# Longer lags and more buffers in the edge stages of a graph kernel, zeros in PSUM written by ScalarE

## The diff under test

Attention: the stages on each engine get longer lags (the spread queries at 2, the scores at 3, the adding at 4 on PE, 5 on GpSimd), `near` has six buffers instead of three, and PE's order in a step changes.

```diff
-        near = s.sb("near", [P, 3, U, P])
+        near = s.sb("near", [P, 6, U, P])
...
-                after(sync, place_ready, g - 3)
                 if g >= 4:
+                    sync.wait_ge(place_ready, g - 3)
...
-                straight_pipeline(groups, [(0, load_records), (1, load_window)])
+                straight_pipeline(groups, [(0, load_records), (2, load_window)])
...
-                straight_pipeline(groups, [(0, gather_sorted), (2, add_window)])
+                straight_pipeline(groups, [(1, gather_sorted), (5, add_window)])
...
-                after(dve, summed, g - 2)
-                dve.tensor_tensor(near[:, g % 3, :, :], w["iota_f"][:, :].unsqueeze(1).to_broadcast([P, U, P]),
+                after(dve, summed, g - 5)
+                dve.tensor_tensor(near[:, g % 6, :, :], w["iota_f"][:, :].unsqueeze(1).to_broadcast([P, U, P]),
...
-                straight_pipeline(groups, [(1, score_edges), (0, find_near), (1, weigh_values)])
+                straight_pipeline(groups, [(3, score_edges), (0, find_near), (3, weigh_values)])
...
-                straight_pipeline(groups, [(1, window_exponentials), (2, copy_window), (0, copy_turned)])
+                straight_pipeline(groups, [(1, copy_turned), (3, window_exponentials), (4, copy_window)])
...
-                straight_pipeline(groups, [(2, add_window), (1, spread_queries), (0, turn_near)])
+                straight_pipeline(groups, [(2, spread_queries), (1, turn_near), (4, add_window)])
```

```diff
-        send = s.sb("send", [P, 2, U], I32)
-        recv = s.sb("recv", [P, 2, U], I32)
+        send = s.sb("send", [P, 4, U], I32)
+        recv = s.sb("recv", [P, 4, U], I32)
         recv_row = s.sb("recv_row", [P, 2, U, P], I32)
-        y = s.sb("y", [P, 2, U, 4])
-        h3_parts = s.sb("h3_parts", [P, 2, U * P])
+        y = s.sb("y", [P, 4, U, 4])
+        h3_parts = s.sb("h3_parts", [P, 3, U * P])
...
-        ps_w = [s.ps(f"ps_w{n}", [P, 4 * MUL]) for n in range(2)]
+        ps_w = [s.ps(f"ps_w{n}", [P, 4 * MUL]) for n in range(4)]
...
+            def load_indices(g):
+                n = g % 4
+                after(sync, to_y_ready, g - 3)
+                after(sync, dot_ready, U * (g - 3))
+                if g >= 4:
+                    for u in range(U):
+                        sync.wait_ge(gathered[U * (g % 2) + u], 16 * (g // 2 - 1))
+                sync.dma_start(send[:, n, :], dram["src_col"][g, :, :]).then_inc(idx_in[n], 16)
+                sync.dma_start(recv[:, n, :], dram["dst_col"][g, :, :]).then_inc(idx_in[n], 16)
+                sync.dma_start(y[:, n, :, :].rearrange("p u k -> p (u k)"), dram["y"][g, :, :]).then_inc(idx_in[n], 16)
+
+            def load_parts(g):
+                n = g % 3
+                after(sync, weighed, U * (g - 2))
+                sync.dma_start(h3_parts[:, n, :], dram["parts"][g, :, :]).then_inc(parts_in[n], 16)
+
+            if windowed:
+                straight_pipeline(groups, [(0, load_indices), (1, load_parts)])
+            else:
...
+            def gather_ahead(k):
+                g, u, n = k // U, k % U, k % G2
+                if u == 0:
+                    indices_in(pool, g)
+                after(pool, prods_ready, k - G2 + 1)
+                pool.indirect_dma_start(node[:, n, :, :].rearrange("p m c -> p (m c)"), None, dram["s_tab"],
+                                        bass.IndirectOffsetOnAxis(ap=send[:, g % 4, u:u + 1], axis=0)).then_inc(gathered[n], 16)
...
-                software_pipeline(pool, tiles, G2, [(0, gather), (G2, add_to_window)])
-                pool.wait_ge(scattered, 16 * tiles // U)
+                straight_pipeline(tiles, [(0, gather_ahead), (G2, add_to_window)])
...
+            def products_ahead(k):
+                j, n = k % 2, k % G2
+                dve.wait_ge(weighed, k + 1)
+                after(dve, summed, k - 1)
+                wts = ps_w[k % 4][:, :].rearrange("p (w c) -> p w c", c=MUL)
...
-            receivers_stage = receivers if windowed else shared_receivers
-            software_pipeline(dve, tiles, G2, [(3, receivers_stage), (5, dots), (6, products)])
+                straight_pipeline(tiles, [(3, receivers_ahead), (5, dots_ahead), (6, products_ahead)])
...
+            def clear(b):
+                for half in range(2):
+                    act.copy(ps_m[b][:, half * D:(half + 1) * D], w["zero"][:, :]).then_inc(cleared, 1)
...
+                if g + 2 < groups:
+                    act.wait_ge(sums_ready, 2 * (g + 1))
+                    clear(b)
...
-                software_pipeline(act, tiles, G2, [(4, first_dot), (7, copy_group)])
+                for b in range(2):
+                    clear(b)
+                straight_pipeline(tiles, [(4, first_dot_ahead), (7, copy_group)])
...
-            def add_up_window(i, slot):
-
-                b, u, j = slot // U, slot % U, slot % 2
-                g = 2 * i + b
-                k = G2 * i + slot
+            def weigh_ahead(k):
+                g, u = k // U, k % U
                 if u == 0:
-                    after(pe, sums_ready, 2 * (g - 1))
-                    for half in range(2):
-
-                        pe.matmul(ps_m[b][:, half * D:(half + 1) * D], w["zero"][:, 0:P], w["zero"][:, :],
-                                  start=True, stop=False, skip_group_check=True)
+                    pe.wait_ge(parts_in[g % 3], 16 * (g // 3) + 16)
+                after(pe, prods_ready, k - 3)
+                parts = h3_parts[:, g % 3, u * P:(u + 1) * P].bitcast(F32R)
+                pe.matmul(ps_w[k % 4][:, :], parts, w["mlp4_hi"][:, :], start=True, stop=False)
+                pe.matmul(ps_w[k % 4][:, :], parts, w["mlp4_lo"][:, :], start=False, stop=True).then_inc(weighed, 1)
+
+            def add_up_window(k):
+                g, u, j = k // U, k % U, k % 2
+                b = g % 2
+                if u == 0:
+                    pe.wait_ge(cleared, 2 * (g + 1))
                     pe.wait_ge(to_y_ready, g + 1)
-                offset = pe.value_load(w["offset"][0:1, bass.ds(k, 1)], min_val=0, max_val=P - SPAN)
+                offset = pe.value_load(w["offset"][0:1, k:k + 1], min_val=0, max_val=P - SPAN)
                 pe.wait_ge(prods_ready, k + 1)
+
...
-            add_up_stage = add_up_window if windowed else add_up
-            software_pipeline(pe, tiles, G2, [(6, weigh), (7, add_up_stage)])
+            if windowed:
+                straight_pipeline(tiles, [(5, weigh_ahead), (7, add_up_window)])
```

```diff
-                    after(sync, multiplied, t - 3)
+                    after(sync, totT_ready, 2 * (t - 3))
...
+            def copy_blocks(i, n):
+                t = 4 * i + n
+                act.wait_ge(tot_in[n], 16 * (i + 1))
+                after(act, multiplied, t - 1)
+                by_block = tot[:, n, :].rearrange("p (r k) -> p k r", k=8)
+                for half in range(2):
+                    act.copy(totT[:, n % 2, half * D:(half + 1) * D].rearrange("p (k r) -> p k r", k=4),
+                             by_block[:, half * 4:(half + 1) * 4, :]).then_inc(totT_ready, 1)
+
+            software_pipeline(act, tiles, 4, [(0, copy_blocks if windowed else copy_turned)])
 
         def tensor_program(pe, windowed):
...
                 t = 4 * i + n
-                if windowed:
-
-                    pe.wait_ge(tot_in[n], 16 * (i + 1))
-                    by_block = tot[:, n, :].rearrange("p (r k) -> p k r", k=8)
-                else:
-                    pe.wait_ge(totT_ready, 2 * (t + 1))
-                    by_block = totT[:, n % 2, :].rearrange("p (k r) -> p k r", k=8)
+                pe.wait_ge(totT_ready, 2 * (t + 1))
+                by_block = totT[:, n % 2, :].rearrange("p (k r) -> p k r", k=8)
```

More of the change, by code:

```diff
@@ L893, in turn_near @@
                 for u in range(U):
-                    last = pe.transpose(ps_turned[g % 2][:, u * P:(u + 1) * P], near[:, g % 3, u, :], w["ident"][:, :])
+                    last = pe.transpose(ps_turned[g % 2][:, u * P:(u + 1) * P], near[:, g % 6, u, :], w["ident"][:, :])
                 last.then_inc(turned, 1)
@@ L908, in add_window @@
                 for u in range(U):
-                    last = pe.matmul(ps_window[g % 2], near[:, g % 3, u, :], m[:, g % 2, u, :],
+                    last = pe.matmul(ps_window[g % 2], near[:, g % 6, u, :], m[:, g % 2, u, :],
                                      start=(u == 0), stop=(u == U - 1))
@@ L1166, in build_messages @@
     tiles = n_edges // P
+    groups = tiles // U
     G2 = 2 * U
@@ L1193, in build_messages @@
         sums = s.sb("sums", [P, 2, MW])
-        ps_w = [s.ps(f"ps_w{n}", [P, 4 * MUL]) for n in range(2)]
+        ps_w = [s.ps(f"ps_w{n}", [P, 4 * MUL]) for n in range(4)]
         ps_m = [s.ps(f"ps_m{n}", [P, MW]) for n in range(2)]
-        idx_in = [s.sem(f"idx_in{b}") for b in range(2)]
-        parts_in = [s.sem(f"parts_in{b}") for b in range(2)]
+        idx_in = [s.sem(f"idx_in{n}") for n in range(4)]
```

(76 more changed lines are left out.)

18 lines of the change are left out of this document (7 added, 11 removed).

## What the kernel has to compute

```python
h = relu(layernorm(x))                       # 6250 nodes x 512
# layer 0: attention over 100000 edges; receivers = src, senders = dst (sorted)
K, Q, V = h @ Wk + bk, h @ Wq + bq, h @ Wv + bv        # 8 heads of 32
att = exp(sum(Q[receivers] * K[senders], -1) / sqrt(32))
att = att / segment_sum(att, receivers)[receivers]
agg = zeros.at[receivers].add(att * V[senders])
x = x + h + relu(relu(relu(agg) @ Wa + ba) @ Wf + bf)
# layer 1: messages over the same edges; sender = src, receiver = dst
x0, x1 = lin(relu(layernorm(x)))             # 128 and 128 x 3 channels a node
w1, w2, w3, w4 = split(mlp(edge_attr_8) @ W_mlp4)      # 4 x 128 an edge
p1 = w1 * s0 * y0;  p2 = w2 * s0 * y1;  p3 = w3 * s1 * y0;  p4 = w4 * (s1 . y1) / sqrt(3)
msg = segment_sum([p1, p4, p2, p3], receiver)          # 1024 values a node
out = x + relu(...) + lin(msg) / 10
```

## Baseline

| what | before |
|---|---|
| time, median of 3 | 6845.49 us (6837.68 to 6847.69) |
| profiled execution, time and span | 6848.34 us, 6846.8 us |
| PE, DVE, ACT, POOL busy | 65%, 50%, 22%, 41% of the span |
| mean granted clock of PE | 0.817 |
| weight loads (PEld) of the output, L1564 | 335 ns each |
| weight loads of the messages, L1445 | 250 ns each |
| ScalarE's copies of a group's sums, L1384 | 2 a group, 1120 ns each |
| zeros by PE, L1439, 4000 to 6600 us of the span | 2 a group, 385 ns each |
| gather of a tile's rows, issue to landing | 3.7 us |

### Profiler output for the unedited kernel

One profiled execution on the slowest core, in us unless ns is written; L12 is line 12 of the kernel. 1 busy time (PEld: TensorE's weight loads), 2 busy tenths in 40 slices (PEclk: granted clock), 3 DMA queues, 4 the chain that ended last, 5 costly groups with the idle time before them and its releaser, 6 DMA issues. The chain is left out here.

```text
span 6846.8 us, 89664 instructions
## 1 busy us (share of the span) xinstructions
PE 4483.7 (65%) x21160; PEld 3697.5 (54%) x21161; DVE 3448.2 (50%) x7379; ACT 1524.3 (22%) x3205; POOL 2840.4 (41%) x2761
## 2 busy tenths in 40 slices
PE   0019877306666666666669877777777777777769
PEld 0018544204444444444449766666666666666669
DVE  8987222104444444444448755555555555555542
ACT  0003566301111111111116422222222222222220
POOL 0017777774444444444430133333333333333320
PEclk9999999757777777777779977777777777777789
DMA  1029333105555555555542355555555555555555
GB/s 37 0 71 316 111 99 101 53 1 131 129 128 130 131 128 128 131 129 129 129 108 81 99 131 130 131 133 131 133 131 130 131 134 133 131 130 134 134 139 195
DMA packets 496686, 823.02 MB, mean 120 GB/s; under 512 B 192737, under 2 KB 280994, under 8 KB 496518
## 3 DMA queue, kind: packets, MB, share of 16 engines
q0 software_dynamic: 206976, 541.27, 34.1%
q1 hardware_dynamic: 288038, 279.08, 13.1%
q10 hardware_dynamic: 1504, 0.76, 0.0%
HBM read 553.75 MB, written 267.05 MB: 120 GB/s over the span
## 5 line engine op out<-in xcount | busy, mean ns | idle before, releaser
L1252 POOL DMA_INDIRECT ms_node<-s_tab,ms_send x784 | 846.7, 1080 | 2017.3 <-DMA ms_y<-in_y 1829.6
L1445 PE MATMUL ms_ps_m<-ms_near_y,ms_prods 128*128 128x96 f32 x6272 | 1105.9, 336 | 714.9 <-DVE ms_prods L1356 714.8
L1445 PEld LDWEIGHTS ms_ps_m<-ms_near_y,ms_prods 128*128 128x128 f32 x6272 | 1092.1, 250 | 885.8 <-issue 803.5
L573 POOL DMA_INDIRECT record<-w_record,w_spot x784 | 820.9, 1047 | 679.3 <-POOLq L1659 440.6
L745 POOL DMA_INDIRECT at_rows<-kv_tab,at_record x784 | 776.0, 990 | 249.8 <-issue 249.5
L821 DVE TENSOR_TENSOR at_prod<-at_ps_q,at_rows 128x1024 f32<-128x1024 f32 x196 | 240.1, 1225 | 1133.1 <-PE at_ps_q L902 1124.6
L894 PE MATMUL at_ps_b<-w_ident,at_near 128*128 128x128 f32 x784 | 174.6, 362 | 933.2 <-DVE at_near L813 933.2
L909 PE MATMUL at_ps_b<-at_m,at_near 128*128 128x264 f32 x1568 | 701.5, 623 | 51.8 <-DVE at_m L831 50.0
L894 PEld LDWEIGHTS at_ps_b<-w_ident,at_near 128*128 128x128 f32 x784 | 112.0, 180 | 1011.8 <-DVE at_near L813 1011.8
L1373 ACT ACTIVATE ms_dot<-ms_node,ms_y 128x128 f32<-128x128 f32 x784 | 312.1, 398 | 1525.1 <-DMA ms_node<-s_tab,ms_send 1520.3
L909 PEld LDWEIGHTS at_ps_b<-at_m,at_near 128*128 128x128 f32 x1568 | 448.1, 298 | 221.6 <-DVE at_m L831 114.5
(11 more groups left out here) (170 smaller groups left out, 7848.6 us busy)
## 6 DMA issues: line engine op xcount, KB each, us to landing
msg_sum<-ms_sums POOLq DMA_DIRECT2D x196, 512.0 KB, 7.2
ms_h_parts<-parts SPq DMA_DIRECT2D x196, 256.0 KB, 6.2
att_sum<-at_sums POOLq DMA_DIRECT2D x196, 132.0 KB, 3.2
msg_sum<-w_zeros SPq DMA_DIRECT2D x50, 512.0 KB
ou_tot<-msg_sum SPq DMA_DIRECT2D x50, 512.0 KB, 3.7
parts<-pj_hT_hi SPq DMA_DIRECT2D x98, 256.0 KB, 2.1
parts<-pj_hT_lo SPq DMA_DIRECT2D x98, 256.0 KB, 2.1
at_q_window<-q_tab SPq DMA_DIRECT2D x196, 128.0 KB, 2.7
```

Source lines behind the costliest of these rows:

```text
L573: pool.indirect_dma_start(dram["record"], bass.IndirectOffsetOnAxis(ap=w["spot"][:, t:t + 1], axis=0), w["record"][:, t, :], None).then_in ...
L1252: pool.indirect_dma_start(node[:, slot, :, :].rearrange("p m c -> p (m c)"), None, dram["s_tab"], bass.IndirectOffsetOnAxis(ap=send[:, b, ...
L1445: return pe.matmul(ps_m[b][:, bass.ds(offset + first, PAD + SPAN)], prods[:, j, product, :], places, start=False, stop=(u == U - 1), skip_ ...
```

## Timing with the edit

The kernel now needs 25.1% less time.

| | before | after |
|---|---|---|
| time, median of 4 | 6845.43 us (6837.68 to 6847.69) | 5123.91 us (5120.24 to 5126.14) |
| span of the profiled execution | 6846.8 us | 5118.2 us |
| mean granted clock of PE | 0.817 | 0.949 |

The ratio is 0.7486 (95% interval 0.7473 to 0.7499): 1721 us faster, 76 us under the predicted range.

What follows compares the result with a forecast made beforehand. Both edge stages were taken as bound by waits between engines, not by any one engine. From 6845 us, attention 600, messages 800 and output 50 were subtracted: 5395, so 5400 us, range 5200 to 5640.

Steps and rivals of the forecast that it cites:

- Direction and the three stages: Whole kernel: faster at chance 0.97; attention to gain 600 us, messages 800 us and output 50 us.
- Attention, 7.1 us a group: Attention: 10.2 us a group falls to 7.1 with chains overlapped by the lags; 196 x 3.1 gives 600 us.
- GpSimd's queue: Attention's next bound: four gathers of 0.99 us, an accumulate and 0.3 us gaps before each, about 6.6 us a group.
- Messages, 9.9 us a group: Messages: 14.0 us a group falls to 9.9, four buffers hiding GpSimd's 9.3 us index wait; 196 x 4.1 gives 800 us.
- The next bound in the messages: Messages: ScalarE's copies of 2 x 1.12 us and new zeros, about 1.2 us, delay the first dot some 2 us.
- The DMA share: Messages, a next bound: DMA engines busy 0.57 of 14.0 us, 8 us a group.
- The chain of accumulates: Messages, a next bound: each accumulate waits for the one before, 7.2 us to land plus about 1.3 us to issue.
- The strongest way to a slower end: PE's clock stays at 1.2 GHz, 14 us a message group; kernel could end at 6900 us; slower has chance 0.02.
- Output: Output: ScalarE's regrouping makes tiles contiguous, shortening PE's weight loads from 335 ns (250 in the messages); 50 us less.

## Afterwards

### Why the prediction was wrong in size, and right and wrong in its reasons

The main cause of the measured 1721 us lies in two places. In the messages (13.96 to 9.39 us a group, 892 us) it is one wait on SyncE's queue: the large load of the parts (256 KB of edge features that PE multiplies) waited 10.8 us a group for its buffer, which PE's weighing frees, and the small index loads stood behind it. It takes both, the order and the wait. Moving only the index loads ahead in the kernel before took 976 us off (6876.14 to 5900.18 us, 9.10 us a group). In the kernel after, the parts in front again, with a wait that is nearly always met, and a later release of the index buffers gave 10.09 us a group; with the parts' old wait and PE's late weighing put back as well it was 13.01. In attention (10.25 to 6.20 us a group, 791 us) it is the new schedule of the stage: with the old attention stage put back alone the kernel took 5894.29 us and attention 10.24 us a group. That the longer lags do it by overlapping the groups' chains is argued from VectorE's wait for the spread queries, 1124.6 us before and 302.9 after; the lags were not put back apart from the `near` buffers and PE's order.

- **Direction and the three stages: right.** The prediction split 1450 us into attention 600, messages 800, output 50; the spans show 791, 892 and 62, less 14 us of longer drain. The total, 5400 us, was 276 us too high, and the range ended 76 us above the measured time.
- **Attention, 7.1 us a group taken for a measured 6.20: the mis-sized term, 191 us of the miss.** GpSimd's queue was named as the next bound, and it is full after the change. But its sum was put at 6.6 us, and 0.5 us of slack was added. Its own terms (four gathers of 0.99 us, an accumulate of 0.98 us, five gaps of 0.3 us) give 6.4 us. The trace after shows four gathers of 1.00 us with 0.30 us before each and an accumulate of 1.02 us that starts with no gap behind the last gather: 6.2 us, and the stage runs at 6.20. No slack belonged there. With one gather of four left out a group took 5.41 us, so the queue is the bound, though 0.79 and not 1.27 us came off: gathers that start beside VectorE's product of the attention values, whose two inputs lie in SBUF, are held until it ends. The DMA engines are not the bound: with half the bytes their share fell from 0.82 to 0.49, and a group took 7.05 us, longer and not shorter, since the last gather of nearly every group then ran into that product.
- **Messages, 9.9 us a group taken for 9.39: 92 us of the miss, and the reason named was the wrong one.** The prediction said that the indices are loaded only when their buffer's last use ends, and that four buffers hide that. But giving up the early release of the index buffers, and the index loads' place in front, cost only 0.70 us a group. The step that failed was to read "GpSimd waits for the indices" as a want of buffers, without asking what the engine that issues them waited for. SyncE's waits answer that in one row: 2012.2 us in 186 groups for PE's weighing. That the messages came out near the forecast all the same is in part luck: the change happened to take that wait away too, with a third parts buffer, earlier weighing and the index loads in front.
- **The next bound in the messages: right in kind.** The prediction said that ScalarE's copy and zeros delay the first dot behind them. VectorE waited 0.9 us a group there (the delay was put at 2 us); with the first dots one step earlier the kernel took 4960.87 us and 8.51 us a group. The DMA share, also named, was not the bound: at 8.51 us a group it rose to 0.83. The chain of accumulates, put at 8.5 us, was not the bound at 9.39 us a group; at 8.51 ScalarE begins to wait for its landings, and whether it holds the stage there is open.
- **The zeros on ScalarE are a loss inside the gain.** They take 1.11 us a group on an engine that the first dot has to wait for; on PE they take 0.6 us. With PE writing them again the kernel took 4971.20 us (ratio to before 0.7226 against 0.7486). The prediction counted their cost, but did not say that the change would be better without them, or with the first dot ahead of them.
- **The strongest way to a slower end did not come.** PE's granted clock rose from 0.78 to 1.00 in the messages and from 0.75 to 0.93 in attention. Before, PE stood still for 3.6 us (at most 5.4) in each group of the messages, and the first tile behind such a pause ran at the low level of 1.2 GHz: 3.5 us from 4996.77 us on, against 1.8 us for the next one at 2.4 GHz. With the pauses gone it stayed at 2.4 GHz in the messages. With the old attention put back, attention alone had 0.75 again. How much of each stage's gain is the clock's was not separated.
- **Output: right.** Weight loads 335 to 196 ns, 3.81 to 2.55 us a tile.

Open: why half rows moved attention's last gather into VectorE's product, what bounds the messages at 8.5 us a group, and what each part of attention's new schedule is worth.

### What to carry to other kernels

When an engine waits for a small load, look at the queue of the engine that issues it before adding buffers: a wait that belongs to a large load further up the same queue holds everything behind it, and a change of order can be all it takes (here 976 us for one moved block). When lags overlap a chain, sum the operations and gaps of the fullest in-order engine as its timeline shows them, add no slack (6.2 us summed, 6.20 measured), and check what another engine does beside them: one operation fewer on that queue gave back 0.79 us of 1.27. Work moved off a busy engine onto an idle one still costs if the idle one stands in the loop: here ScalarE was busy only half of the time, and 1.11 us of zeros on it, in front of a dot that VectorE waits for, made a group 0.81 us longer.

### What the runs showed of the hardware that was not expected

- GpSimd's issue cost does not follow bytes: a gather of 128 rows took 0.96 to 1.05 us and 0.30 us of gap with rows of 2 KB and of 1 KB alike, unless a VectorE operation with two inputs in SBUF ran beside it (next point).
- A gather on GpSimd is held while VectorE runs an operation with two inputs in SBUF. With rows of 1 KB in attention, 159 of the 164 gathers that start during the product of the values took 1.1 to 2.0 us and ended 0.82 to 0.84 us after its end; the other five start within 0.03 us of its start. With three gathers a group it was 77 of 88, at 0.82 to 0.93 us. The 336 gathers with 1 KB rows that start during VectorE's two operations of the scores (one input in SBUF and one in PSUM, or a single input) took 0.96 to 1.01 us. The accumulates are not held: 110 of them start inside that product in the kernel after and take 0.98 to 1.05 us. The Trainium skill, "SBUF — State Buffer", section "SBUF: two separate sides", says that a VectorE operation with two SBUF inputs and a GpSimd operation that reads SBUF lock each other out for a whole instruction. The gathers agree with it and the accumulates don't; no run here took the product away.
- Semaphore waits are spent on the issuing queue, not in the DMA. The Trainium skill, "DMA: Bandwidth & Descriptors", section "Anatomy of one DMA — SWDGE (gpsimd) path", says so, and this case agrees: before, SyncE waited 10.8 us a group in the messages, and the index loads behind that wait were issued only after it (the parts at 5000.68 us, the indices from 5001.62 us on).
- ScalarE needs 586 ns to write 128x512 zeros into PSUM, where PE's bf16 matmul of that size takes 385 ns; two take 1.11 us on ScalarE and 0.60 us on PE.
